# One root moved ahead of three gathers, one normalisation moved ahead of the exponentials, and a prefetch hint on TensorE's dense loop

### What does this kernel compute?

```python
x = _layernorm(x + _L0_attn_ref(x, ...))        # gated recurrence
x = _layernorm(x + _L0_xattn_ref(x, ctx, ...))  # decayed linear attention on the context
x = _layernorm(x + _L0_ffn_ref(x, ...))         # mixture of 8 experts, top 2, with capacity
x = _layernorm(x + _L1_attn_ref(x, ...))        # causal attention, 2 heads of 128, half rope
x = _layernorm(x + _L1_xattn_ref(x, ctx, mask, ...))
x = _layernorm(x + _L1_ffn_ref(x, ...))         # 64 small experts, top 4: the dense loop

# end of _L0_ffn_ref: each token gathers the rows of its two experts
out = jnp.sum(gate[..., None] * y[topi, pos_c], axis=1)

# _L1_attn_ref
q = frac_rope(einsum('btm,mhd->bhtd', x, wq)) * D_HEAD ** (-0.5)
k = frac_rope(einsum('btm,mhd->bhtd', x, wk)) * D_HEAD ** (-0.5)
s = einsum('bhid,bhjd->bhij', q, k) - NEG * less(i, j)
p = softmax(s, axis=-1)
return einsum('bhim,hdm->...', einsum('bhij,bhjd->bhid', p, v), wo)

# _L1_ffn_ref: per token and chosen expert, silu(x @ down) @ up, weighted
```

### What was edited?

Three edits. On GpSimd the first of a step's four gathers is issued, then the root and shift of unit t-1 (`root_and_shift`), then the other three gathers; before, all four came first. On ScalarE the normalisation of that unit (`ln_result` of `u0`) stands ahead of the copy of the attention result `oF` and the exponentials, and no longer behind the key copy.

```diff
-def pipelined(eng, count, lag, step, unroll=2, peel=0, first=0, tail=None):
+def only(eng):
+    return type(mybir.ALL_ENGINES)([eng.engine])
+
+def pipelined(eng, count, lag, step, unroll=2, peel=0, first=0, tail=None, hint=False):
...
-    with eng.Fori(0, (count - head - peel) // unroll) as i:
+    with eng.bass.Fori(0, (count - head - peel) // unroll, engines=only(eng), hint_back_edge=hint) as i:
...
@@ c_gpsimd
+            def gather(u, kb):
+                k, b = divmod(kb, UB)
+                nc.gpsimd.indirect_dma_start(
+                    out=C["y"][:, u.p, k, b, :], out_offset=None, in_=y_d,
+                    in_offset=bass.IndirectOffsetOnAxis(ap=c_idx_t[:, u.p, k, b:b + 1], axis=0),
+                    ).then_inc(c_y[u.p], 16)
...
                     carry(pool, 3)
-                    for k in range(TOP0):
-                        for b in range(UB):
-                            nc.gpsimd.indirect_dma_start(
-                                out=C["y"][:, u.p, k, b, :], out_offset=None, in_=y_d,
-                                in_offset=bass.IndirectOffsetOnAxis(ap=c_idx_t[:, u.p, k, b:b + 1], axis=0),
-                                ).then_inc(c_y[u.p], 16)
+                    gather(u, 0)
                 if u0:
                     root_and_shift(pool, u0, C_st3, ln3)
+                if u:
+                    for kb in range(1, TOP0 * UB):
+                        gather(u, kb)
@@ c_scalar
+                if u0:
+                    done(act, c_r4, u0.back(4))
+                    ln_result(act, u0, C["r"], C["x3"][:, u0.c % 4], C_st3, ln3)
                 if u3:
                     done(act, c_o, u3)
                     done(act, c_wo, u3.back(1))
...
                     nc.scalar.activation(C["k"][64:P], ...).then_inc(c_k2, 1)
-                if u0:
-                    done(act, c_r4, u0.back(4))
-                    ln_result(act, u0, C["r"], C["x3"][:, u0.c % 4], C_st3, ln3)
@@ d_tensor
-            pipelined(pe, UNITS, D_LAG, step, unroll=4, first=2)
+            pipelined(pe, UNITS, D_LAG, step, unroll=4, first=2, hint=True)
```

### What did one profiled run look like?

How to read it: one execution, slowest core, us unless ns; L and a number is a source line. 1 busy time by engine, 2 the same in 40 slices (tenths; PEclk the granted TensorE clock), 3 DMA queues, 4 the chain that set the end, 5 groups by cost and what they waited for, 6 DMA issues and landing times.

```text
span 1626.9 us, 34299 instructions
## 1 busy us (share of the span) xinstructions
PE 1491.5 (92%) x12682; PEld 1336.0 (82%) x12682; DVE 1114.1 (68%) x2303; ACT 817.1 (50%) x1559; POOL 582.9 (36%) x684
## 2 busy tenths in 40 slices
PE   5899989899999999788898779999979999999997
PEld 3777878799999999776777568888769999999997
DVE  3899988645665555147887558888757676767674
ACT  6777832344455445236667547656424444434442
POOL 2656540312111220137776213223124443444443
PEclk8999999899999999899999889999889999999998
DMA  6222253222232330252232322221035546363633
GB/s 205 72 79 77 77 176 129 78 91 68 63 103 91 104 104 27 61 191 78 83 99 91 108 89 74 80 80 61 28 80 121 111 95 125 78 124 72 129 71 65
DMA packets 118159, 152.11 MB, mean 93 GB/s; under 512 B 10090, under 2 KB 102852, under 8 KB 117508
## 3 DMA queue, kind: packets, MB, share of 16 engines
q1 hardware_dynamic: 110068, 127.48, 28.4%
q0 software_dynamic: 6560, 19.02, 4.1%
q10 hardware_dynamic: 1392, 3.70, 0.6%
HBM read 111.37 MB, written 38.80 MB: 92 GB/s over the span
## 4 chain that ended last, share of the span: by engine, by line
PE 33%; DVE 6%; DMA 6%; issue 5%; ACT 5%; SPq 2%; POOL 1%; DVEq 0%; ACTq 0%; POOLq 0%
PE psum L531 10%; PE psum L1888 4%; DMA arena_x<-wT_d 4%; PE psum L1462 4%; PE psum L506 3%; PE psum L498 3%; PE psum L1865 2%; PE psum L1856 2%; DMA wT_d<-arena_w 1%; DVE psum L2473 1%; ACT arena_y L1562 1%; PE psum L1850 1%; PE psum L1843 1%; ACT arena_y L1579 1%; PE psum L490 1%
## 5 line engine op out<-in xcount | busy, mean ns | idle before, releaser
L2244 POOL TENSOR_TENSOR d_g_parts<-arena_w,d_g_parts 128x512 fp32r<-128x512 f32 x128 | 166.4, 1300 | 250.1 <-ACT d_g_parts L2376 238.4
L531 PE MATMUL psum<-d_v_high,d_g_parts 128*128 128x256 f32 x1024 | 206.7, 285 | 7.3 <-DVE arena_x L2014 3.7
L531 PE MATMUL psum<-d_x_parts,d_v_high 128*128 128x256 f32 x1024 | 195.6, 289 | 2.7 <-issue 1.7
L531 PE MATMUL psum<-m_w_high,m_h_parts 128*128 128x256 f32 x1024 | 188.0, 284 | 0.0
L1226 ACT ACTIVATE arena_x<-psum,b_e 128x512 f32<-128x512 f32 x128 | 88.3, 690 | 190.1 <-PE psum L531 88.6
L531 PEld LDWEIGHTS psum<-d_v_high,d_g_parts 128*128 128x128 f32 x1024 | 169.0, 192 | 9.6 <-issue 6.2
L1154 POOL DMA_INDIRECT arena_x<-x_d,slot_row x64 | 66.7, 1042 | 293.6 <-PE psum L1200 229.4
L531 PEld LDWEIGHTS psum<-d_x_parts,d_v_high 128*128 128x128 f32 x1024 | 160.8, 193 | 9.7 <-DVE arena_w L2479 4.9
L531 PE MATMUL psum<-m_xF_parts,m_w_high 128*128 128x512 f32 x512 | 159.9, 394 | 2.1 <-DVE m_xF_parts L526 2.1
L531 PEld LDWEIGHTS psum<-m_w_high,m_h_parts 128*128 128x128 f32 x1024 | 160.7, 192 | 0.0
L531 PE MATMUL psum<-d_x_parts,d_vd_low 128*128 128x256 f32 x512 | 145.8, 285 | 0.0
(11 more groups left out here) (284 smaller groups left out, 3725.8 us busy)
## 6 DMA issues: line engine op xcount, KB each, us to landing
arena_x<-wT_d SPq DMA_DIRECT2D x128, 256.0 KB, 5.7
arena_y<-in_L_ffn_w SPq DMA_DIRECT2D x16, 1024.0 KB, 7.9
x_d<-arena_x SPq DMA_DIRECT2D x32, 256.0 KB, 2.2
y_d<-arena_x SPq DMA_DIRECT2D x16, 512.0 KB, 9.1
arena_x<-kv_d SPq DMA_DIRECT2D x16, 512.0 KB, 3.6
kv_d<-arena_x SPq DMA_DIRECT2D x9, 512.0 KB, 2.9
arena_x<-in_x SPq DMA_DIRECT2D x16, 256.0 KB, 2.9
arena_x<-in_ctx SPq DMA_DIRECT2D x16, 256.0 KB, 3.1
```

The source lines that it names most:

```text
L531: ins = nc.tensor.matmul(dst, left[a_], right[b_], start=start and k == 0, stop=stop and k == 2, skip_group_check=True)
L2244: nc.gpsimd.tensor_tensor(K["gP"][:, s % 4, 1], K["g"][:, s % 2], K["gP"][:, s % 4, 0].bitcast(F32), ALU.subtract).then_inc(d_gl, 1)
```

### How fast was the old version?

| what | value |
|---|---|
| median of 3 runs | 1621.77 us (1620.92 to 1625.04) |
| profiled execution | 1628.72 us, span 1626.9 us |
| PE / PEld busy | 92% / 82% of the span |
| DVE / ACT / POOL busy | 68% / 50% / 36% |
| mean granted TensorE clock | 0.965 of full speed |
| causal stage, steady part, 745 to 899 us | PE 136.75 us busy of 154.00, clock 1.00 |
| dense loop, 1440 to 1460 us | PE 17.49 us busy of 20.00, clock 0.91 |
| dense loop, 1460 to 1480 us | PE 20.00 us busy of 20.00, clock 1.00 |
| gathers of the causal stage | 3.3 us from issue to landing (median) |

### Faster or slower?

About level: a run takes 0.47% less time than it did.

| | before | after |
|---|---|---|
| median of 9 runs each | 1622.04 us (1619.95 to 1625.6) | 1613.92 us (1612.32 to 1619.55) |
| ratio, with its 95% interval | | 0.9953 (0.9938 to 0.9968) |
| span of the profiled execution | 1626.9 us | 1612.1 us |

What follows compares the result with a forecast made beforehand. A loop through TensorE and ScalarE was taken to set the causal unit of 11.8 us, with a two-unit loop through VectorE next; 1621.8 - 10 (causal) - 1.7 (prefetch) = 1610 us, range 1604.5 to 1615.5.

Steps and rivals of the forecast that it cites:

- The main cause: Causal attention: an earlier root lets the 1.09 us normalisation fill ScalarE's 3.03 us idle gap, leaving the TensorE-ScalarE loop.
- 0.7 us of the 1.09 us: Causal stage: expected gain per 11.8 us unit, because not all of the normalisation's time comes back.
- a second loop: Causal stage: attention result through VectorE to row maximum and exponentials, two units per turn, allowing 11.0 us per unit.
- the slack of 0.5 us: Causal stage: slack assumed in the second loop, used in (2 x 11.8 - 0.5 - 1.09) / 2 = 11.0 us.
- 14 units of 0.7 us: Causal stage: 0.7 us saved per unit over about 14 units, 10 us in all.
- the gathers stay hidden: Causal stage: three gathers issued 1 us later land in 3.3 us, within 4.6 us until the mix, barely hidden.
- half of 3.4 us: Dense loop's branch back: a working prefetch returns up to 3.4 us; half counted, 1.7 us, its survival being unsure.
- 1.7 us more: Dense loop, behind TensorE's 1.74 us pause: granted clock 0.58 for about 4 us costs some 1.7 us more.
- The danger that was named: Causal stage: a late root makes the normalisation hold back ScalarE's copy and exponentials, 0.3 us per unit, about 1626 us; slower 0.03.

### Why the prediction came out as it did

The measured median was 1613.92 us; forecast were 1610 us and a range of 1604.5 to 1615.5. The change saved 8.1 us where 11.7 were forecast, so the time lies inside the range by 1.6 us, near its upper end.

**The main cause, as forecast.** A unit of the causal stage fell from 11.81 to 11.13 us, because the normalisation of 1.09 us left the loop in which ScalarE holds up TensorE's projections, and went into 3 us in which ScalarE had idled. With the two causal edits and no hint the kernel took 1612.70 us where the kernel before took 1623.85 us (ratio 0.9942, 0.9923 to 0.9962). It takes both edits. With the root moved alone the kernel took 1623.49 us (0.9991, 0.9978 to 1.0005) and a unit 11.82 us. With the normalisation moved alone, its root still behind four gathers, it took 1659.94 us (1.0242) and a unit 15.1 us (mean of units 3 to 13).

**The size per unit: right, in part by luck.** I expected 0.7 us of the 1.09 us, since a second loop, two units long, would take over at 11.0 us. Measured: 0.68 us. But 11.0 us is 0.8 us under 11.8, so the 0.7 did not follow from my own sum, and the slack of 0.5 us in it was an estimate that no row shows: between the end of the row maximum and the first exponential the kernel before has 0.67 us in the unit that I read (815.37 to 816.04), and 0.34 to 0.87 us over its steady units. With the smallest, 0.34 us, the sum gives 11.1 us. That second loop was only nearly the one I named. I led it through the row maximum and the exponentials; the chain of waits leads it through the row maximum and then VectorE's key products to the reciprocal of the sums, 10.56 us of VectorE's work in a row. In the unit checked, both paths reach the scaling within 0.1 us of each other: the key copy on ScalarE ended at 823.09, the reciprocal at 823.17. The step over the row maximum that I had named binds too: in seven of the twelve steady units the exponentials start 0.03 to 0.04 us behind it. That VectorE holds the unit was tested: with 0.65 us of its mixing left out, a unit took 10.88 us instead of 11.09 us. Which of the ways on from the mixes holds it, over the row maximum and the reciprocal or over the root and the normalisation, that run doesn't settle, as it shortened both.

**The number of units: mis-sized.** I counted 14 units of 0.7 us, 10 us. The stage, from the first scores to the last, gave 7.6 us (174.3 to 166.7). The twelve distances of units 3 to 14 shrank by 8.1 us together, that of unit 2 by 0.2. The last one stayed at 8.38 us, and the first grew from 12.33 to 13.08 us. While the stage fills, its chain runs over a gather and its landing, as three of the four gathers are now issued later: VectorE waits 1.0 us ahead of its mix at 723.36. Of that, only 0.3 us reaches TensorE as idle time (one wait of 3.25 us where it was 2.93). The rest goes with the clock: within this first distance the granted clock was at 0.50 for 5.2 us (732.8 to 738.0) where it had been for 3.4 us (736.1 to 739.5). In the steady part the gathers stay hidden, as forecast: no wait for a gather shows there.

**The prefetch: its stage right, its share of the whole not settled.** I counted half of 3.4 us. The pause of 1.7 to 2.0 us at the branch back stands in all six traces without the hint and in none of the three with it. Nor is the loop's code fetched again: with the hint, queue 8, which carries instructions, moved nothing for 120 us or more around the loop's second turn, in all three traces, where the kernel before moved 10 packets of 16 KB in about that time. From the first to the fourteenth dense output the traces without it took 340.4 to 345.1 us and those with it 337.0 to 338.0 us, some 5 us less. The Trainium skill, "Runtime: NRT & Kernel Launch", section "Instruction fetch mechanics", says that a taken branch to code outside the window that the sequencer holds must wait for a fetch. By that rule a pause falls at the branch back, and the traces of the six kernels without the prefetch agree, with 1.67 to 1.97 us.

In time measured over the whole kernel the share does not show. The whole change and the causal edits without the hint, on one chip, took 1615.44 and 1615.65 us, with intervals of about 4 us to either side; the hint alone had a ratio of 0.9986 (0.9969 to 1.0004). Between the causal and the dense stage the executions scatter from 333 to 341 us, and the two with the whole change lie high there, at 338.8 and 340.6 us. Whether that is chance, or gives the hint's gain back, stays open.

**The clock behind the pause: a step that failed.** I charged the pause with 1.7 us more, for a granted clock near 0.58. In the six traces with the pause the clock fell to 0.50, the 1.2 GHz level, right behind it in three and stayed at 1.00 there in the other three. Two of these three still had the long step of 28.3 and 28.5 us, against 28.4 us before, and one execution with the fall had a step of 25.96 us. The dip is not what makes that step long. The Trainium skill, "TensorE: Matmul & The Clock Gate", Part 1, gives the clock that follows TensorE's own activity two levels, 1.2 and 2.4 GHz; the traces agree, as windows of 2 us at 0.50 and at 1.00 show, and the 0.58 that I had read was a window holding both.

**The danger that was named was real.** As the strongest way to slower I gave a late root that holds back ScalarE's copy and the exponentials. With three more gathers ahead of the root that happened, at 3.3 us per unit, far above the 0.3 us that I had priced. About 1.1 us of it is the output projection, which took 2.95 us in the mean instead of 1.89 us, as the clock fell to 0.50 during or just behind TensorE's waits of some 3 us. In the kernel after, the same wait is there too, only small: in seven of twelve steady units the copy starts 0.17 to 0.34 us after TensorE's result, released by the end of the normalisation (820.25 us and 820.27 in one of them). In five of the seven the exponentials would have waited for the row maximum all the same.

### What carries over to other kernels?

When a step of an in-order engine is moved into its idle gap, look up when the step's own inputs are ready: here the move paid 0.7 us per unit with its producer moved too, nothing with the producer alone, and cost 3.3 us per unit without it, a third of that through the lower clock that the new waits brought. Before a gain is counted in full, walk the next loop through the other engines, add up its pieces, and count how many units it spans; that gave 11.0 us for a unit that measured 11.13. Count only the units of the steady part, and look at the fill by itself.

### What was not expected of the hardware?

- Every two-turn run of the dense loop without a prefetch shows a pause of 1.67 to 1.97 us on TensorE at the branch back, and none shows it with one. The step behind it is longer too: 27.0 to 28.0 us without, 25.9 to 26.2 us with. Why the second step gains as well was not tested.
- With the hint the loop's second turn ran without instructions being fetched again: 85 packets of queue 8 over the whole program in each of the three traces with it, 94 in each of the six without. The 10 packets that the kernel before moved between 1440 and 1558 us reach beyond the pause, over both steps that are longer without the hint; that they are what makes these steps longer is likely and not shown.
- The same pause of under 2 us was followed by the lower clock in three of six executions of programs whose dense stage is the same.
- Stages with unchanged code scatter: 333.1 to 340.6 us between the causal and the dense stage over nine profiled executions. A stage's gain of 4 us could be read from a trace, and not from the whole.
